# Second layer's attention in another step order, with the query product moved to the score banks

## The chip, the cores and the metric

The kernel runs on one core of one Trainium2 chip. The time is the device time of one execution in microseconds (us); of repeated executions the median is given. The engines are PE (TensorE, matrix multiply), DVE (VectorE), ACT (ScalarE), POOL (GpSimd) and SP, whose queue issues most DMAs. Each engine works through its own list in program order and waits on semaphores.

## The reference, cut to what matters

Two layers, each `x = x + attention(xn) * silu(experts(xn))`, over 16 sequences of 512 tokens with 16 heads. The change lies in the attention of the second layer:

```python
q, k, v = split(xn @ c_attn_w.T + c_attn_b)          # 16 heads of 8
q_lat, k_lat, v_lat = latent(q), latent(k), latent(v) # 8 -> 32, with bias
q_lat, k_lat = rope(q_lat), rope(k_lat)
q_for_k = q_lat @ wqk_w.T + wqk_b
att = softmax(causal(q_for_k @ k_lat.T * 32 ** -0.5))
y = (att @ v_lat) @ l2o_w.T + l2o_b
out = y.reshape(B, T, C) @ cproj_w.T + cproj_b
```

## The kernel before

The function `attend_latent` works in 64 **units**, one for each sequence (16) and group of 4 heads (4). A unit has four **steps**, kb0 to kb3, one for each block of 128 keys. Every engine's list is written out by hand, step by step, in a function `step`; a loop over the sequences repeats four units.

A unit's data pass through a pipeline several units long, so each step of unit u also holds work for later units. On PE:

- `scores`: the scores of unit u for the step's keys (four products at kb0 and kb1, two at kb2, one at kb3), into three PSUM banks `ps_s`. ACT takes the exponentials from there into `probs` (`weigh`), and POOL clears the upper triangle of the diagonal block (`affine_select`, which counts `selected`).
- `with_v`: `probs` times v, two steps later, into one bank `ps_o`. After the four steps ACT copies it out (`o_copied`), and PE turns it with four transposes (`turn_out`).
- `for_maxima`: the same scores with queries on the partitions, `LEAD` steps ahead, into four banks `ps_m`. DVE takes each row's maximum (`largest`). One unit has 1, 2, 4 and 4 such products for its four query blocks.
- When a unit's maxima are complete DVE splits them into a high and a low part (`split`: a cast, then a subtraction, which counts `m_split`); PE transposes the parts (`turn_m`), DVE copies them out (`leave_m`), and SP sends them by a DMA into two extra rows of q (`m_in`), from where the score product subtracts them. The first score product of a unit waits for that DMA.
- `project` (products z, ka, kb), five units ahead: DVE makes `z_mixed` and `k_mixed` of them (`mix_z`, `mix_k`, the rotation by angles). `make_q` is two products in full float32 from `z_mixed`; DVE adds the bias into `q_sum` (`leave_q`). `project_x` (q8, k8) comes once in four units, 7 units ahead.
- `q_sum` and `k_sum` (POOL) are split into high and low parts: ACT makes the high ones, POOL the low ones (`parts`, counted by `k_lo` and `q_lo`). SP then places them in `qk` with 12 DMAs (`place`, three units ahead).

SP's list in a unit: two loads of rows of `xn`; the 12 DMAs of `place`; the DMA of the maxima; the load of v; three loads of `x8`. POOL also sends two rows per unit to the experts' slots (`scatter`: two small copies, a wait, an indirect DMA).

The four `ps_m` banks are handed out in the order of the table `ORDER`: a product waits until DVE has drained the product four places before it.

```python
ORDER = [((7, "q8"), (LEAD, 0), (LEAD, 1), (4, "q"), (LEAD, 2), (LEAD, 3)),
         ((LEAD, 0), (LEAD, 1), (5, "ka"), (LEAD, 2), (LEAD, 3)),
         ((5, "z"), (LEAD, 0), (1, "turn"), (7, "k8")),
         ((5, "kb"), (LEAD, 0), (LEAD, 1), (-1, "out"))]
```

Of the kernel before, what the change touches and what calls it, by code (L numbers as in the profile page):

```python
# [34 lines left out]
TPB = SEQ // P  # L35
# [1821 lines left out]
def attend_latent(nc, L, w):  # L1857
# [9 lines left out]
    LEAD = 6  # L1867
# [7 lines left out]
    S_BASE = [0, 4, 8, 10]  # L1875
    S_UNIT = 11
    S_BATCH = GROUPS * S_UNIT
    S_BANKS = 3
    with ExitStack() as ctx:
# [89 lines left out]
        def m_items(qb):  # L1969
# [3 lines left out]
        ORDER = [((7, "q8"), (LEAD, 0), (LEAD, 1), (4, "q"), (LEAD, 2), (LEAD, 3)),  # L1973
                 ((LEAD, 0), (LEAD, 1), (5, "ka"), (LEAD, 2), (LEAD, 3)),
                 ((5, "z"), (LEAD, 0), (1, "turn"), (7, "k8")),
                 ((5, "kb"), (LEAD, 0), (LEAD, 1), (-1, "out"))]
# [19 lines left out]

        def s_item(b, offset, i):


            nb, g, kb, _, _ = at(b, offset)  # L2000
            place = S_UNIT * g + S_BASE[kb] + i
            if place >= S_BANKS:
                free = S_BATCH * nb + place - S_BANKS + 1
            else:
                last = max(p for p in range(S_BATCH) if p % S_BANKS == place)
                free = S_BATCH * (nb - 1) + last + 1
            return S_BATCH * nb + place, place % S_BANKS, free

        def s_before(b, offset):

            nb, g, kb, _, _ = at(b, offset)
            return S_BATCH * nb + S_UNIT * g + S_BASE[kb]

# [6 lines left out]
        with nc.Block() as block:  # L2020
            @block.sync
            def _(sp):
# [6 lines left out]
                def place(b, offset):  # L2029
# [3 lines left out]
                    if inside(u - GROUPS, UNITS):  # L2033
                        carried(sp, (k_lo, 1), *made, (s_mm, s_before(b, offset)))
                    else:
                        carried(sp, (k_lo, 1), *made)
# [6 lines left out]
                def step(b, offset):  # L2043
# [14 lines left out]
                    if kb == 2 and inside(u + 1, UNITS):  # L2058
                        mg = unit_at(b, offset, 1)[1]

                        sp.wait_ge(drained, item(b, offset, "turn")[0] + 1)
# [6 lines left out]
                    if kb == 3 and inside(xu, UNITS):  # L2068
# [9 lines left out]
                    if kb == 3:  # L2078
                        ob, og, ou = unit_at(b, offset, -1)
                        if og == GROUPS - 1 and inside(ou, UNITS):  # L2080

                            sp.wait_ge(drained, item(b, offset, "out")[0] + 1)
# [7 lines left out]
            def _(pool):  # L2090
# [28 lines left out]
                def step(b, offset):  # L2119
# [23 lines left out]
                    if kb >= TPB - 2 and inside(u, UNITS):  # L2143
                        scatter(nb, g, kb - (TPB - 2))
                    if inside(n, STEPS):

                        carried(pool, (exps, 1), (exps, s_before(b, offset + 1)))
# [10 lines left out]
            def _(act):  # L2158
                dispatch_act(act)

                def weigh(b, offset, i):

                    _, _, kb, n, _ = at(b, offset)
                    number, r, _ = s_item(b, offset, i)
# [7 lines left out]

                def step(b, offset):
# [5 lines left out]
                    for i in range(scores // 2):  # L2179
                        weigh(b, offset, i)  # L2180
                    if kb == 1 and inside(fu, UNITS):
                        act.wait_ge(summed, fu + 1)
# [3 lines left out]
                    if kb == 2 and inside(fu, UNITS):  # L2186
                        act.wait_ge(drained, item(b, offset - 2, "q")[0] + 1)
                        if inside(eu, UNITS):
                            act.wait_ge(qk_in[eg], 16 * LOADS * (eb + 1))
# [21 lines left out]
            def _(dve):  # L2211
# [63 lines left out]
                def leave_q(b, offset):  # L2275

                    u = unit_at(b, offset, 4)[2]
                    if not inside(u, UNITS):
                        return
# [349 lines left out]
```

## Time and profile before

| | us |
|---|---|
| median of 3 runs | 3103.35 (3100.64 to 3106.88) |
| profiled execution, its own time | 3101.58 |
| profiled execution, its span | 3099.7 |
| second layer's attention, first score product to last DVE instruction | 1724.7 to about 2604 |

In the profile every time is measured from the start of the span. PE's busy time counts matmuls whose ends are modelled, so two neighbours can overlap; what a product costs is read from its start to the next one's start.

### The profile page before, as it was taken

To read this page: it belongs to the slowest core of one execution; us is meant where nothing else is said; L and a number is where in the kernel's file an instruction comes from. 1 tells how busy PE (TensorE), PEld (TensorE's weight loads), DVE (VectorE), ACT (ScalarE), POOL (GpSimd) and SP (SyncE) were. 2 spreads that over 40 slices of the span, in tenths; PEclk is the share of its full clock that TensorE was granted. 3 is DMA by queue.
4 is the path that set the end of the run, shared out by engine and by line. 5 is a ranking of instruction groups with operands and counts; after the bars stand their busy time and mean duration, and the time that the engine had idled before them with its cause. 6 is when DMAs were issued, how large, how long until landed. Compare 5 with 4: busy or idle time off the path is not lost. (4 is left out here: it accounts for less than half of the span.)

```text
span 3099.7 us, 62557 instructions
## 1 busy us (share of the span) xinstructions
PE 2692.3 (87%) x15886; PEld 1845.8 (60%) x15886; DVE 1991.1 (64%) x4849; ACT 1378.8 (44%) x2189; POOL 1117.8 (36%) x1622
## 2 busy tenths in 40 slices
PE   3649999999999779999572899999999997999985
PEld 2424545545545369999561555555555555999974
DVE  2688888888888513221375778888788884333327
ACT  1316666666666512222350455545455554444431
POOL 1031111111111235540012566666666664554100
PEclk9969999999999989999755899999999999999995
DMA  6934444444444376662591777777777774777439
GB/s 221 272 79 72 71 75 70 72 67 74 71 74 71 72 254 213 212 192 71 165 297 47 166 173 168 173 171 173 171 173 167 174 173 129 228 230 225 127 94 281
DMA packets 517053, 465.58 MB, mean 150 GB/s; under 512 B 118416, under 2 KB 376304, under 8 KB 514672
## 3 DMA queue, kind: packets, MB, share of 16 engines
q1 hardware_dynamic: 471120, 396.42, 54.3%
q0 software_dynamic: 20000, 55.68, 5.0%
q10 hardware_dynamic: 25856, 12.59, 1.4%
q8 instruction: 33, 0.54, 0.1%
q14 instruction: 44, 0.36, 0.0%
HBM read 221.14 MB, written 115.41 MB: 109 GB/s over the span
## 5 line engine op out<-in xcount | busy, mean ns | idle before, releaser
L1539 DVE TENSOR_REDUCE d_maxima<-d_ps_m 128x1 f32<-128x512 f32 x1024 | 676.2, 688 | 106.3 <-PE d_ps_m L1612 96.3
L1504 ACT ACTIVATE d_probs<-d_ps_s 128x1024 f32<-128x1024 f32 x512 | 503.7, 1022 | 368.9 <-PE d_ps_s L1593 368.9
L2169 ACT ACTIVATE d_probs<-d_ps_s 128x512 f32<-128x512 f32 (+1 forms) x704 | 371.7, 562 | 412.0 <-PE d_ps_s L2369 404.1
L1612 PE MATMUL d_ps_m<-d_k,d_q 96*128 96x512 f32 x1024 | 397.6, 432 | 19.8 <-DVE d_ps_o L1520 19.3
L1018 PEld LDWEIGHTS c_ps_y<-c_down,c_hT 128*128 128x128 f32 x3328 | 404.7, 192 | 10.9
L1018 PE MATMUL c_ps_y<-c_down,c_hT 128*128 128x128 f32 x3328 | 405.5, 275 | 0.0
L1007 PE MATMUL c_ps_h<-c_xT,c_up 128*128 128x256 f32 x1664 | 399.8, 384 | 0.0
L1042 POOL DMA_INDIRECT routed<-c_y,c_tags x288 | 277.3, 963 | 286.7 <-DVE c_y L1117 213.3
L1472 POOL DMA_INDIRECT slots_in<-d_rows,d_index x128 | 124.0, 969 | 691.0 <-DMA d_rows<-xn 632.0
L1612 PEld LDWEIGHTS d_ps_m<-d_k,d_q 96*128 96x128 f32 x1024 | 195.9, 191 | 275.8 <-DVE d_maxima L1539 220.9
L2369 PE MATMUL d_ps_s<-d_qk 98*128 98x512 f32 (+3 forms) x1024 | 331.8, 376 | 31.0 <-DMA d_qk<-d_mT 30.9
L1593 PE MATMUL d_ps_s<-d_q,d_k 98*128 98x512 f32 x1024 | 332.7, 407 | 0.0
L2238 DVE CUSTOM_DVE_ANT_0 d_masked<-d_ps_m,mask 128x384 f32<-128x384 f32 (+1 forms) x512 | 297.2, 619 | 48.4 <-PE d_ps_m L2394 47.9
L1007 PEld LDWEIGHTS c_ps_h<-c_xT,c_up 128*128 128x128 f32 x1664 | 304.1, 193 | 33.8
L1628 PE MATMUL d_ps_o<-d_probs,d_v 128*9 128x512 f32 x2048 | 267.7, 594 | 33.5 <-ACT d_o L1513 32.9
L2394 PE MATMUL d_ps_m<-d_qk 96*128 96x128 f32 (+3 forms) x1024 | 283.2, 329 | 0.3 <-DVE d_q_sum L2282 0.3
L1070 ACT ACTIVATE c_hT<-c_ps_h,c_up 128x256 f32<-128x256 f32 x416 | 163.3, 475 | 225.9 <-PE c_ps_h L1007 225.9
L2369 PEld LDWEIGHTS d_ps_s<-d_qk 98*128 98x128 f32 x1024 | 175.5, 190 | 120.6 <-issue 67.9
L1065 ACT ACTIVATE c_hT<-c_ps_h 128x1024 f32<-128x1024 f32 x104 | 106.5, 1024 | 315.0 <-PE c_ps_h L1007 315.0
L1593 PEld LDWEIGHTS d_ps_s<-d_q,d_k 98*128 98x128 f32 x1024 | 185.4, 191 | 37.8 <-ACT d_probs L1504 2.2
L2394 PEld LDWEIGHTS d_ps_m<-d_qk 96*128 96x128 f32 x1024 | 187.3, 193 | 34.1 <-issue 18.4
L2149 POOL TENSOR_SCALAR_AFFINE_SELECT d_probs<-d_probs 128x512 f32<-128x512 f32 x256 | 163.3, 638 | 119.6 <-ACT d_probs L2169 116.9
(292 smaller groups left out, 3494.0 us busy)
## 6 DMA issues: line engine op xcount, KB each, us to landing
d_qk<-d_parts SPq DMA_DIRECT2D x768, 128.0 KB
c_down<-in_down SPq DMA_DIRECT2D x152, 256.0 KB, 2.9
d_x<-d_x_parts SPq DMA_DIRECT2D x192, 128.0 KB, 2.4
c_up<-in_up SPq DMA_DIRECT2D x76, 258.0 KB, 2.7
c_up<-in_up SPq DMA_DIRECT2D x76, 256.0 KB, 2.7
c_rows<-slots_in SPq DMA_DIRECT2D x144, 132.0 KB, 2.6
d_q<-q SPq DMA_DIRECT2D x128, 128.0 KB
d_rows<-xn SPq DMA_DIRECT2D x256, 64.0 KB, 2.4
```

The lines of the kernel that those rows point to most:

```text
L1007: mm = pe.matmul(ps_h[s][:, j * SLOTS:(j + 1) * SLOTS], up[:, i, j * P:(j + 1) * P], xT[:, s, :], start=True, stop=True)
L1018: mm = pe.matmul(out, hT[:, s, j, a * P:(a + 1) * P], down[:, i, j, :], start=(j == 0), stop=(j == FB - 1))
L1042: pool.indirect_dma_start(L.routed, bass.IndirectOffsetOnAxis(ap=tags[:, i, a, 0:1].bitcast(I32), axis=0), y[:, i, a, :], None).then_inc(r ...
L1504: act.activation(probs[:, offset % PROBS, 2 * pair:2 * pair + 2, 0:wide], pair_scores(kb, pair), ACT.Exp, scale=L.scale).then_inc(exps, 1)
L1539: dve.tensor_reduce(maxima[:, h, qb:qb + 1], ps_m[r][:, :], AX.X, ALU.max).then_inc(drained, 1)
L1593: mm = pe.matmul(out_ps, k[g][0:M_ROW + 2, h, kb * P:(kb + 1) * P], q[g][0:M_ROW + 2, h, first(kb):SEQ], start=True, stop=True)
L1612: mm = pe.matmul(bank[:, 0:wide], q[g][0:M_ROW, h, qb * P:(qb + 1) * P], k[g][0:M_ROW, h, 0:wide], start=True, stop=True)
L1628: mm = pe.matmul(ps_o[32 * h:32 * h + VC, first(kb):SEQ], v[:, g, kb, h, :], probs[:, offset % PROBS, h, 0:SEQ - first(kb)], start=(kb == ...
L2169: act.activation(probs[kb][:, i * heads:(i + 1) * heads, :], ps_s[r][:, 0:heads * wide].rearrange("p (h n) -> p h n", h=heads), ACT.Exp, s ...
L2238: dve.tensor_tensor_reduce(masked_scores[:, item(b, offset, i)[1], 0:width(qb)], bank[:, 0:width(qb)], w["mask"][:, SEQ - width(qb):SEQ], ...
L2369: mm = pe.matmul(ps_s[r][:, j * wide:(j + 1) * wide], k[g][0:M_ROW + 2, h, kb * P:(kb + 1) * P], q[g][0:M_ROW + 2, h, first(kb):SEQ], star ...
L2394: mm = pe.matmul(bank[:, j * wide:(j + 1) * wide], q[g][0:M_ROW, h, qb * P:(qb + 1) * P], k[g][0:M_ROW, h, 0:wide], start=qb >= 2, stop=j ...
```

## The change

Only the second layer's attention changes. `LEAD` goes from 6 to 8 steps, so the maxima of unit u+2 are taken during unit u, and step kb holds query block kb. Product z moves from kb2 to kb0, kb from kb3 to kb1, the transpose of the maxima from kb2 to kb0 (its DMA on SP from kb2 to kb1), k8 from kb2 to kb1, `turn_out` from kb3 to kb2, the split of the maxima from the end of kb1 to the end of kb3. On POOL the scatters go from kb2 and kb3 to kb1 and kb2, `K_LO` from kb1 to kb3, the `x_lo` pair from kb2 to kb0. The loads of `x8` go on SP from behind the load of v to ahead of it. `make_q` writes to a score bank, where ACT takes it out (`ACT.Identity` with the bias) in place of DVE.

```diff
-    LEAD = 6
+    LEAD = 2 * TPB
@@
-        ORDER = [((7, "q8"), (LEAD, 0), (LEAD, 1), (4, "q"), (LEAD, 2), (LEAD, 3)),
...
+        ORDER = [((7, "q8"), (LEAD, 0), (5, "z"), (1, "turn")),
...
@@
-                    if kb == 2 and inside(u + 1, UNITS):
+                    if kb == 1 and inside(u + 1, UNITS):
                         mg = unit_at(b, offset, 1)[1]
@@
                     if kb == 0 and inside(fu, UNITS):
 
-                        pool.wait_ge(drained, item(b, offset - 1, "kb")[0] + 1)
+                        pool.wait_ge(drained, item(b, offset + 1 - TPB, "kb")[0] + 1)
                         wait(pool, k_lo, fu)
                         pool.tensor_tensor(k_sum[:, :], k_mixed[:, 0, :], k_mixed[:, 1, :], ALU.add
                                            ).then_inc(summed, 1)
-                    if kb == 1 and inside(fu, UNITS):
-                        pool.wait_ge(k_hi, fu + 1)
-                        pool.tensor_tensor(parts[:, side, K_LO], k_sum[:, :], parts[:, side, K_HI], ALU.subtract
-                                           ).then_inc(k_lo, 1)
                     if kb == 2 and inside(fu, UNITS):
                         pool.wait_ge(q_hi, fu + 1)
                         pool.tensor_tensor(parts[:, side, Q_LO], q_sum[:, :], parts[:, side, Q_HI], ALU.subtract
                                            ).then_inc(q_lo, 1)
+                    if kb == 3 and inside(fu, UNITS):
+                        pool.wait_ge(k_hi, fu + 1)
+                        pool.tensor_tensor(parts[:, side, K_LO], k_sum[:, :], parts[:, side, K_HI], ALU.subtract
+                                           ).then_inc(k_lo, 1)
                     xb, xg, xu = unit_at(b, offset, 6)
-                    if kb == 2 and xg == 0 and inside(xu, UNITS):
+                    if kb == 0 and xg == 0 and inside(xu, UNITS):
@@
-                    if kb >= TPB - 2 and inside(u, UNITS):
-                        scatter(nb, g, kb - (TPB - 2))
+                    if kb in (1, 2) and inside(u, UNITS):
+                        scatter(nb, g, kb - 1)
@@
+                def leave_q(b, offset):
+
+                    u = unit_at(b, offset, 5)[2]
+                    if not inside(u, UNITS):
+                        return
+                    number, r = s_item(b, offset, "q")
+                    act.wait_ge(s_mm, number + 1)
+                    wait(act, q_lo, u)
+                    act.activation(q_sum[:, :], ps_s[r][:, :], ACT.Identity, bias=w["bqk"][:, 0:1]).then_inc(exps, 1)
@@
+                    if kb == 3:
+                        leave_q(b, offset)
@@
                     if kb == 1:
                         mix_k(b, offset, "ka")
+                    largest(b, offset, 1)
+                    if kb == 1:
+                        mix_k(b, offset, "kb")
+                        leave_x(b, offset, 1, "k8")
                     largest(b, offset, 2)
                     largest(b, offset, 3)
-                    if kb == 1:
+                    if kb == 2:
+                        leave_out(b, offset)
+                    if kb == 3:
                         split(b, offset)
```

The next pieces are PE's list around the transpose of the maxima (`d_m_parts` holds the split maxima, `d_maskr` the mask that opens a maxima product, `d_x` with `wzq` the product z). Before, from the last scores of kb2 on:

```order
L2369 MATMUL d_ps_s<-d_qk 128x256
L2435 REGISTER_ALU
L2439 MATMUL d_ps_o<-d_probs,d_v 9x512 [waits d_o_copied,d_selected]
L2439 MATMUL d_ps_o<-d_probs,d_v 9x512 x3
L2449 ISA
L60 REGISTER_ALU [waits d_m_split]
L2450 MATMUL d_ps_m<-ident,d_m_parts 32x128 [waits d_drained]
L60 REGISTER_ALU
L2369 MATMUL d_ps_s<-d_qk 128x128 [waits d_exps]
```

Of the change, from the first scores of kb0 on:

```order
L60 REGISTER_ALU
L2393 MATMUL d_ps_m<-d_maskr,d_identr 128x512 [waits d_drained]
L2396 MATMUL d_ps_m<-d_qk 128x128 x4
L60 REGISTER_ALU
L2371 MATMUL d_ps_s<-d_qk 128x512 [waits d_exps]
L2406 ISA
L60 REGISTER_ALU [waits d_x_in0]
L2409 MATMUL d_ps_m<-d_x,wzq 128x512 [waits d_drained]
L2452 ISA
L60 REGISTER_ALU [waits d_m_split]
L2453 MATMUL d_ps_m<-ident,d_m_parts 32x128 [waits d_drained]
L60 REGISTER_ALU
```

The wait for `m_split` stood behind the longest product with v; it now stands behind one maxima product, two score products and z, and the third score product of the unit is queued behind it.

POOL's list, from the last `affine_select` of one unit to that of the next step but one. Before:

```order
L2149 AFFINE_SELECT d_probs<-d_probs 128x512 [waits d_exps]
L2125 REGISTER_ALU
L2127 TENSOR_TENSOR d_k_sum<-d_k_mixed 128x512 [waits d_k_lo,d_drained]
L68 REGISTER_ALU
L2149 AFFINE_SELECT d_probs<-d_probs 128x4x128 [waits d_exps]
L2130 REGISTER_ALU
L2131 TENSOR_TENSOR d_parts<-d_k_sum,d_parts 128x512 [waits d_k_hi]
L68 REGISTER_ALU
L2149 AFFINE_SELECT d_probs<-d_probs 128x4x128 [waits d_exps]
```

Of the change, from the third step's `affine_select` on, in the unit that also makes the two `x_lo` parts:

```order
L2151 AFFINE_SELECT d_probs<-d_probs 128x4x128 [waits d_exps]
L2137 TENSOR_TENSOR d_parts<-d_k_sum,d_parts 128x512 [waits d_k_hi]
L68 REGISTER_ALU
L2151 AFFINE_SELECT d_probs<-d_probs 128x512 [waits d_exps]
L2127 REGISTER_ALU
L2129 TENSOR_TENSOR d_k_sum<-d_k_mixed 128x512 [waits d_k_lo,d_drained]
L2142 ISA
L2143 TENSOR_TENSOR d_x_parts<-d_x_made,d_x_parts 128x512 [waits d_x_hi]
L2142 REGISTER_ALU
L2143 TENSOR_TENSOR d_x_parts<-d_x_made,d_x_parts 128x512 [waits d_x_hi]
L68 REGISTER_ALU
L2151 AFFINE_SELECT d_probs<-d_probs 128x4x128 [waits d_exps]
```

The low part of k now stands directly ahead of the last `affine_select` and the sum k, so these three follow each other; in one unit of four the two `x_lo` subtractions follow them.

## Rows read from the trace of the kernel before

**Rows 1.** Busy us of PE, PEld, DVE, ACT, POOL; PEclk, DMA share, GB/s.
```profile
1807.20:2530.90 723.70, 687.24 (x4163) 408.51 (x4160) 590.13 (x1535) 378.01 (x754) 488.88 (x703) 1.00 0.74 172
```

**Rows 2.** The transpose of the maxima, once a unit, 1800 to 2500 us.
```profile
L2450 PE MATMUL d_ps_m<-ident,d_m_parts x50: 283/284/287, 1807.2 to 2489.7; 128*32 128x128 f32 x50
```

**Rows 3.** Chain of waits, 1800 to 2500 us: total us, times, longest.
```profile
PEld d_ps_m L2462 <- DVE d_maxima L2233: 32.2, 50, 0.6
PE d_ps_s L2369 <- DMA d_qk<-d_mT: 20.8, 37, 0.8
PE d_ps_o L2439 <- ACT d_o L2206: 4.3, 13, 0.3
```

**Rows 4.** PE in order of time, one unit: start, length, instruction.
```profile
2044.05 0.28 PE L2450 MATMUL d_ps_m<-ident,d_m_parts 128*32 128x128 f32 x1
...
2046.94 0.66 PE L2462 MATMUL d_ps_m<-ident,d_o 128*128 128x128 f32 x4
2048.22 0.49 PE L2369 MATMUL d_ps_s<-d_qk 98*128 98x512 f32 x1 [0.62 <-DMA d_qk<-d_mT]
...
2048.72 0.39 PE L2369 MATMUL d_ps_s<-d_qk 98*128 98x512 f32 x1
2048.95 0.34 PE L2394 MATMUL d_ps_m<-d_qk 96*128 96x384 f32 x1
...
2051.08 0.34 PE L2394 MATMUL d_ps_m<-d_qk 96*128 96x384 f32 x1
2051.34 0.62 PE L2439 MATMUL d_ps_o<-d_probs,d_v 128*9 128x256 f32 x8
2051.89 0.50 PE L2369 MATMUL d_ps_s<-d_qk 98*128 98x512 f32 x1
...
2057.58 0.28 PE L2450 MATMUL d_ps_m<-ident,d_m_parts 128*32 128x128 f32 x1
```

**Rows 5.** DVE in order of time, the end of a unit's maxima.
```profile
2055.85 0.68 DVE L2238 CUSTOM_DVE_ANT_0 d_masked<-d_ps_m,mask 128x512 f32<-128x512 f32 x1
...
2056.58 0.61 DVE L2290 CAST d_m_parts<-d_maxima 128x16 fp32r<-128x16 f32 x1
2057.23 0.17 DVE L2292 TENSOR_TENSOR d_m_parts<-d_maxima,d_m_parts 128x16 fp32r<-128x16 f32 x1
```

**Rows 6.** The cast of the maxima, 1800 to 2500 us: ns min/median/max.
```profile
L2290 DVE CAST d_m_parts<-d_maxima x50: 174/328/622, 1806.3 to 2488.4; 128x16 fp32r<-128x16 f32 x50
```

**Rows 7.** POOL in order of time, the same stretch.
```profile
2050.48 0.19 POOL L2109 COPY d_index<-slot 128x1 int32 x1
...
2052.66 0.64 POOL L2149 TENSOR_SCALAR_AFFINE_SELECT d_probs<-d_probs 128x512 f32<-128x512 f32 x1
2053.26 1.28 POOL L2127 TENSOR_TENSOR d_k_sum<-d_k_mixed 128x512 f32<-128x512 f32 x1
2054.49 0.63 POOL L2149 TENSOR_SCALAR_AFFINE_SELECT d_probs<-d_probs 128x512 f32<-128x512 f32 x1
...
2056.53 0.63 POOL L2149 TENSOR_SCALAR_AFFINE_SELECT d_probs<-d_probs 128x512 f32<-128x512 f32 x1
```

**Rows 8.** ACT in order of time, the same unit.
```profile
2051.28 0.60 ACT L2169 ACTIVATE d_probs<-d_ps_s 128x512 f32<-128x512 f32 x1 [1.37 <-PE d_ps_s L2369]
```

**Rows 9.** SP's queue in order of time: DMA issues.
```profile
2045.66 0.68 SPq L2063 DMA_DIRECT2D d_qk<-d_mT  x1
...
2051.14 7.65 SPq L2039 DMA_DIRECT2D d_qk<-d_parts  x12
```

**Rows 10.** PE in order of time at the end: first score products of units 59, 62 and 63.
```profile
2548.56 0.50 PE L2369 MATMUL d_ps_s<-d_qk 98*128 98x512 f32 x1 [0.42 <-DMA d_qk<-d_mT]
...
2580.87 0.50 PE L2369 MATMUL d_ps_s<-d_qk 98*128 98x512 f32 x1
...
2590.73 0.96 PE L2369 MATMUL d_ps_s<-d_qk 98*128 98x512 f32 x3 [1.09 <-DMA d_qk<-d_mT]
2596.66 0.66 PE L2369 MATMUL d_ps_s<-d_qk 98*128 98x128 f32 x4
```

More of the change, by code:

```diff
@@ L1995, in item, with last_score @@
             return PER_LOOP * (b - 1) + number, number % BANKS
-        def s_item(b, offset, i):
[L2000 to L2012, printed above, removed]
+        s_items = {}
+        for n in range(-AHEAD, STEPS + TPB):
+            for i in range(GH // HEADS_PER[n % TPB]):
+                if inside(n, STEPS):
+                    s_items[n, i] = len(s_items)
+            if n % TPB == TPB - 1 and inside(n // TPB + 5, UNITS):
+                s_items[n, "q"] = len(s_items)
+        S_LOOP = s_items[2 * PER_BATCH, 0] - s_items[PER_BATCH, 0]
+        assert S_LOOP % S_BANKS == 0
+        def s_item(b, offset, i):
+            if isinstance(b, int):
+                number = s_items[PER_BATCH * b + offset, i]
+                return number, number % S_BANKS
+            number = s_items[PER_BATCH + offset, i]
+            return S_LOOP * (b - 1) + number, number % S_BANKS
+        def last_score(b, offset):
+            return s_item(b, offset, GH // HEADS_PER[at(b, offset)[2]] - 1)[0]
         def width(qb):
@@ L2067, in step @@
                     xb, xg, xu = unit_at(b, offset, 6)
-                    if kb == 3 and inside(xu, UNITS):
+                    if kb == 1 and inside(xu, UNITS):
                         if inside(xu - GROUPS, UNITS):
@@ L2178, in step @@
                     scores = GH // HEADS_PER[kb] if inside(n, STEPS) else 0
-                    for i in range(scores // 2):
+                    for i in range(scores - scores // 2):
                         weigh(b, offset, i)
+                    if kb == 3:
+                        leave_q(b, offset)
                     if kb == 1 and inside(fu, UNITS):
+                        act.wait_ge(exps, s_item(b, offset - 2, "q")[0] + 1)
+                        if inside(eu, UNITS):
+                            act.wait_ge(qk_in[eg], 16 * LOADS * (eb + 1))
+                        act.activation(parts[:, side, Q_HI], q_sum[:, :], ACT.Copy).then_inc(q_hi, 1)
+                    if kb == 2 and inside(fu, UNITS):
                         act.wait_ge(summed, fu + 1)
@@ L2185, in step @@
                         act.activation(parts[:, side, K_HI], k_sum[:, :], ACT.Copy).then_inc(k_hi, 1)
[L2186 to L2189, printed above, removed]
-                        act.activation(parts[:, side, Q_HI], q_sum[:, :], ACT.Copy).then_inc(q_hi, 1)
-                    xb, xg, xu = unit_at(b, offset, 6)
-                    if kb == 1 and xg == 0 and inside(xu, UNITS):
-                        act.wait_ge(drained, item(b, offset - TPB + 1, "k8")[0] + 2)
+                    xb, xg, xu = unit_at(b, offset, 7)
+                    if kb == 3 and xg == 0 and inside(xu, UNITS):
+                        act.wait_ge(drained, item(b, offset - 2, "k8")[0] + 2)
                         if inside(xu - 1, UNITS):
@@ L2198, in step @@
                             act.activation(x_parts[:, X_HI[i], :], x_made[:, i, :], ACT.Copy).then_inc(x_hi, 1)
-                    for i in range(scores // 2, scores):
+                    for i in range(scores - scores // 2, scores):
                         weigh(b, offset, i)
@@ L2273, in leave_x @@
                     dve.tensor_copy(x_made[:, i, :], bank[:, :]).then_inc(drained, 2)
[L2275 to L2279, printed above, removed]
-                    bank = drain(b, offset, "q")
-                    wait(dve, q_lo, u)
-                    dve.tensor_scalar(q_sum[:, :], bank[:, :], w["bqk"][:, 0:1], None, ALU.add).then_inc(drained, 1)
                 def split(b, offset):
```

102 lines of the change are left out of this document (50 added, 52 removed).

## The prediction

> **What bounds the kernel now.** I read the stage first by the busy times of each engine in a long stretch of it. Between 1807 and 2531 us PE is busy 687 of 724 us (95%) at the full clock (1.00), DVE 82%, POOL 68%, ACT 52% [rows 1]. So PE is the engine to watch, but 95% by modelled ends does not say that it never waits. The transpose of the maxima comes once a unit and gives the period: 50 of them, the first at 1807.2 and the last at 2489.7, so 682.5 / 49 = 13.93 us a unit, or 55.7 us for the four units of a sequence [rows 2]. In the unit shown it is 13.53, from 2044.05 to 2057.58 [rows 4]; the unit with q8 and k8 is longer: 55.7 less three plain ones leaves 15.1 for it.
>
> Next come the waits. After `turn_out` at 2046.94 (0.66 long) the unit's first score product starts only at 2048.22: PE stood for 0.62 us until the DMA of the maxima had landed, and the product then held PE for 0.33 us to the next start, where the same width half a microsecond later takes 0.23 [rows 4]. Over 50 units this wait is 20.8 us of PE, and PE's weight loader waited 32.2 us ahead of `turn_out` for DVE to drain a bank [rows 3]. Taking 0.62 + 0.10 and about half a microsecond of the short bank waits from 13.53 leaves about 12.3 us of PE's own work in a unit. This is an estimate, and it is the floor under the change if nothing else binds.
>
> The third thing to see is a neighbour of DVE. The cast that opens the split of the maxima takes 0.17 us in some units and up to 0.62 in others [rows 6]. In the unit shown it starts at 2056.58 and ends at 2057.19 [rows 5]; POOL's `affine_select` runs from 2056.53 to 2057.16 [rows 7]. The cast ends 0.03 us after the POOL instruction that was running.
>
> **What the change removes and moves.** PE's products are the same ones, so their work stays at 12.3 us, and at 12.3 + 1.7 in the unit with q8 and k8 (15.1 less 13.5 is 1.6, and a little of q8 and k8 may lie under a wait now). The bias of the query product leaves DVE and costs ACT about 0.6, as an exponential of that width [rows 8]; ACT stands at 52%, and the copy lies at kb3, where ACT has only one more exponential, so I take it at nothing. If ACT had to wait there, the score bank would be held, and the third score product of the next unit would be late; there are some 2 us in hand for that (estimate).
>
> The DMA of the maxima now has three steps of time in place of one. On SP it stands behind the 12 DMAs of `place` (7.65 us), as before [rows 9]. These wait for `K_LO`, which POOL now makes at the end of kb3, so they start near the end of the unit before and end some 7.3 us into the unit; the maxima are issued then and land 2.5 us later (2045.66 to 2048.22 in the unit shown, 2.5 at most [rows 4, 9]), at about 9.8 of 13. That takes the wait of 0.72 us a unit away, and the short bank waits with it, since a step no longer asks DVE for a rotation right ahead of a maxima product.
>
> **Where the stall goes.** The transpose of the maxima is now fourth on PE after a unit's start. S stands for one score product: S 0.23, the maxima product with its mask 0.23 + 0.45, S 0.23, z 0.23 make 1.4 us. The last maxima product before stands directly ahead of the unit's first score. It ends about 0.17 into the unit; DVE starts 0.15 later and needs 0.68 [rows 5], so the cast is ready to start at about 1.04. Left alone it and the subtraction need 0.17 + 0.04 + 0.17, and the transpose would start at 1.5, next to no wait. But the list of POOL has `K_LO`, `affine_select` and the sum k one behind the other there. If the sum is running, the cast ends when the sum ends.
>
> That closes a ring through three engines, and its length is the unit's period:
>
> - POOL from the first `affine_select` of a unit to the end of the sum k of the next: four selects at 0.60 (2052.66 to 2053.26), `Q_LO` and `K_LO` at 1.23 each, as the sum (2053.26 to 2054.49), two scatters at 2.18 (2050.48 to 2052.66), the sum itself 1.28 [rows 7]: 2.40 + 2.46 + 4.36 + 1.28 = 10.50.
> - The cast ends 0.03 later, then 0.04 + 0.17 for the subtraction [rows 5]: 0.24.
> - Handover, transpose and start of the third score product: between 0.07 and 0.33; I take 0.25.
> - The third score product 0.23, the product with v of kb2 0.55 with 0.09 ahead of it (2051.08 to 2051.34 is 0.26, of which the maxima product is 0.17), the fourth score product 0.50 [rows 4], its exponential 0.04 + 0.60 [rows 8], handover to POOL 0.10: 2.11.
>
> Sum 13.10 us. PE fits in: 12.3, plus 0.25 for the first product with v, which waits for the copy of `ps_o` (now reached with only two short maxima products and a score pair ahead of it; it waited 0.3 at most before [rows 3]), plus 0.55 at the transpose. The sum k then runs from 0.2 to 1.5 us of the unit, and the cast's 1.04 lies inside, so the ring is consistent with itself. A plain unit is 13.1.
>
> In the unit with q8 and k8 PE reaches the transpose 0.86 later and does not wait: 12.3 + 0.25 + 1.7 = 14.2. In the unit after it the two `x_lo` subtractions follow the sum k at once. The trace has no subtraction of the split beside a POOL instruction. Its bounds: not held, and the unit is 12.9; held once by `x_lo`, 1.25 longer less what POOL's later start gives back, 13.9; cast and subtraction held by one each, 15.2. I take 13.9, since the cast next to it was held by exactly one instruction [rows 5, 7].
>
> The Trainium skill, page "SBUF — State Buffer", section "SBUF: two separate sides", says that DVE and POOL share one pair of ports under an exclusive lock, held for a whole instruction, and that DVE needs it in its two-port modes and with two SBUF inputs against a POOL instruction that reads SBUF. The cast's rows agree (0.61 against 0.17); that the subtraction, with two SBUF inputs, is held as well is shown by no row here. By the rule the unit is 13.9 or more; without it for the subtraction, 12.9, which would take another 15 us off the total.
>
> **The sum.** A sequence takes 13.1 + 14.2 + 13.9 + 13.1 = 54.3 us in place of 55.7: 1.4 less. Units 0 to 58 have the full content, 14.75 sequences: -20.7 us. At the end, unit 62 took 9.86 us (2580.87 to 2590.73), waiting 1.1 for the maxima; the last unit reached kb3 in 5.93 (2590.73 to 2596.66) [rows 10]. Without maxima and without that wait unit 62 should take 7.3: -2.5; units 59 to 61 (32.3 us now, 2548.56 to 2580.87) lose about 1. At the start the maxima of two units instead of one and a half come ahead of the first score, but that score waits for `place` of unit 2 on SP either way; I add 1.5. Together -22.7. The profiled execution took 3101.6, so 3079; the median of the runs is 1.8 higher, so **3080**.
>
> **The rivals.**
>
> *The port does not bind (22%).* The cast slips in between two POOL instructions and PE is the limit: 12.3 + 0.25 + 0.1 in plain units, 14.2 and 12.9 in the others: 52.4 a sequence, 3.3 less, 49 us over 14.75 sequences and 2 at the ends. SP speaks against going lower: from the issue of the maxima to the end of `place` it took 13.1 us (2045.66 to 2058.79 [rows 9]) with little waiting. That gives 3052.
>
> *The gain is eaten (20%).* POOL's ring is longer by 0.3 to 0.5 us: its second select has only about 0.2 us in hand behind the exponentials of kb1, and the scatter's wait of 0.87 lies in it twice. Then plain units take 13.5, as the shown unit does now, a sequence 55.4, and with 2 at the ends the time is 3092 to 3108, about 3098.
>
> *Slower (16%).* The same ring with a longer POOL part. A unit costs 13.93 now, so the ring decides when POOL's part grows by about 0.85 us, for instance when the select of kb1 waits that long for exponentials that stand behind k's and v's products and behind `q_hi` on ACT. At 1.2 us more, plain units take 14.3, the other two 14.3 and 14.6: 57.5 a sequence, +27 and the ends -2: 3128; at the point itself 3103.
>
> The forecast itself has 42%, with 3068 to 3092 as its own range. From the bounds (the floor at 3052, 6 lower if a unit's own work is 0.1 us less than estimated, and the eaten gain at 3108, 2 higher without the gain at the ends) the range is 3046 to 3110; it leaves out most of the slower case and a little of the first rival. A measurement of this kernel can tell about 0.2%, 6 us. The forecast and the first rival are faster by more; of the third case about a fifth is, the rest is no change, and the slower case holds a little of no change: faster 0.68, same 0.17, slower 0.15.
>
> **What would show it.** The period of the transpose of the maxima should be 13.1 in two units of four. The first score of a unit should no longer wait for the DMA of the maxima. PE should wait at the transpose for the subtraction on DVE, about 0.5 us, and the cast should take up to 0.6 and end with the sum k on POOL. After q8 and k8 the next unit should show the subtraction at about 1.4 us. POOL should have almost no idle time between the select of kb1 and the sum k. I would be wrong if the cast took 0.17 everywhere (first rival), or if POOL waited for ACT inside that stretch, or if PE waited for the copy of `ps_o` by more than 0.6 us.

## Result, and the profile after

The changed kernel takes 3142.57 us (median of 4 runs, 3140.31 to 3144.91); the kernel before, run beside it, 3102.51 (3100.64 to 3106.88). The ratio is 1.0127, with a 95% interval of 1.011 to 1.0145: **40 us slower**, where 23 us faster was forecast, and outside the range of 3046 to 3110. The profiled execution took 3142.19 us with a span of 3140.2, so it stands for the median.

Read first the same stretch as [rows 1]: busy time of PE, PEld, DVE, ACT and POOL, then the granted clock of PE, the DMA share and GB/s.

```profile
1807.20:2530.90 723.70, 666.57 (x3961) 393.80 (x3953) 567.09 (x1412) 401.64 (x767) 464.57 (x671) 0.96 0.70 163
```

PE did about 200 products fewer in the same time, is 92% busy where it was 95%, and its clock is 0.96 where it was 1.00. So PE waits for something, and then also runs slower. The starts of the transpose of the maxima (the turn), which gave the period in [rows 2] and [rows 4], say in which unit. The profile after, PE in order of time, turns alone; in brackets how long PE had been idle, and for whom:

```profile
2005.66 0.28 PE L2453 MATMUL d_ps_m<-ident,d_m_parts 128*32 128x128 f32 x1
...
2018.92 0.28 PE L2453 MATMUL d_ps_m<-ident,d_m_parts 128*32 128x128 f32 x1 [0.34 <-DVE d_m_parts L2297]
...
2032.94 0.28 PE L2453 MATMUL d_ps_m<-ident,d_m_parts 128*32 128x128 f32 x1 [0.18 <-DVE d_x_made L2287]
...
2049.25 0.28 PE L2453 MATMUL d_ps_m<-ident,d_m_parts 128*32 128x128 f32 x1 [2.66 <-DVE d_m_parts L2297]
...
2063.76 0.28 PE L2453 MATMUL d_ps_m<-ident,d_m_parts 128*32 128x128 f32 x1
```

The four intervals are 13.26, 14.02, 16.31 and 14.51 us; forecast were 13.1, 14.2, 13.9 and 13.1. The sequence takes 58.1 us in place of 54.3 (55.7 before). Two units are as forecast; the third, at whose end PE waits 2.66 us for the split, and the one behind it are not. Over the stretch of [rows 3] the waits of PE are these (total us, times, longest):

```profile
PE d_ps_m L2453 <- DVE d_m_parts L2297: 34.9, 24, 2.7
PE d_ps_o L2442 <- ACT d_o L2220: 14.5, 47, 0.3
```

The wait for the DMA of the maxima (20.8 us in [rows 3]) has gone, as forecast; a wait at the turn has come, of 2.7 us in one unit of four. What holds it is read in the lists of DVE and POOL in order of time, one sequence on:

```profile
2103.39 0.69 DVE L2252 CUSTOM_DVE_ANT_0 d_masked<-d_ps_m,mask 128x512 f32<-128x512 f32 x1 [0.49 <-PE d_ps_m L2396]
...
2104.12 2.85 DVE L2295 CAST d_m_parts<-d_maxima 128x16 fp32r<-128x16 f32 x1
2107.01 0.17 DVE L2297 TENSOR_TENSOR d_m_parts<-d_maxima,d_m_parts 128x16 fp32r<-128x16 f32 x1
...
2103.21 1.29 POOL L2129 TENSOR_TENSOR d_k_sum<-d_k_mixed 128x512 f32<-128x512 f32 x1
2104.47 2.47 POOL L2143 TENSOR_TENSOR d_x_parts<-d_x_made,d_x_parts 128x512 fp32r<-128x512 f32 x2
2110.53 0.64 POOL L2151 TENSOR_SCALAR_AFFINE_SELECT d_probs<-d_probs 128x512 f32<-128x512 f32 x1 [3.59 <-ACT d_probs L2171]
```

The cast of 128x16 numbers, 0.17 us by itself [rows 6], takes 2.85. It starts while POOL adds the sum k, and ends at 2106.97, 0.03 us after the second subtraction by `x_lo`: it was held by three POOL instructions in a row. Then POOL idles 3.59 us, for it waits for exponentials that stand behind the turn. The last thing to see is PE's clock ahead of, in and behind this wait (columns as in the first row above):

```profile
2100.00:2103.95 3.95, 3.95 (x21) 1.88 (x20) 2.75 (x8) 2.38 (x5) 3.93 (x5) 1.00 0.37 88
2103.95:2107.31 3.36, 0.69 (x4) 0.25 (x4) 3.16 (x4) 0.84 (x2) 2.99 (x3) 1.00 0.87 200
2107.31:2111.00 3.69, 3.69 (x16) 2.25 (x17) 2.19 (x4) 1.58 (x3) 0.47 (x1) 0.54 0.91 206
```

After the wait PE is granted 0.54 for 3.7 us, mostly the lower of its two levels (1.2 of 2.4 GHz). The fourth interval, which holds such a stretch, is 14.51 and not 13.26: 1.25 us more. The same follows each of the twelve waits of this length between 1850 and 2520 us; behind one of them the slow stretch is longer, and the interval 16.98.

### The profile page after: what moved, and what is told of

Its sections match the earlier page's. It is cut to its first block and busy times, and to the rows that moved or that the text cites. A ratio compares the mean times of both kernels' runs of the same rounds, so it can differ in the third digit from the quotient of the medians.

```text
span 3140.2 us, 62476 instructions
## 1 busy us (share of the span) xinstructions
PE 2713.0 (86%) x15886; PEld 1854.2 (59%) x15886; DVE 1995.6 (64%) x4785; ACT 1433.0 (46%) x2253; POOL 1111.7 (35%) x1622
## 5 line engine op out<-in xcount | busy, mean ns | idle before, releaser
L2171 ACT ACTIVATE d_probs<-d_ps_s 128x512 f32<-128x512 f32 (+1 forms) x704 | 381.3, 561 | 307.6 <-PE d_ps_s L2371 304.2
L2371 PE MATMUL d_ps_s<-d_qk 98*128 98x512 f32 (+3 forms) x1024 | 299.8, 366 | 0.4 <-ACT d_probs L2171 0.3
L2396 PE MATMUL d_ps_m<-d_qk 96*128 96x128 f32 (+3 forms) x1024 | 293.2, 369 | 0.4 <-DVE d_k_mixed L2266 0.2
L2396 PEld LDWEIGHTS d_ps_m<-d_qk 96*128 96x128 f32 x1024 | 179.1, 199 | 129.1 <-DVE d_maxima L2252 58.3
L2442 PE MATMUL d_ps_o<-d_probs,d_v 128*9 128x512 f32 (+3 forms) x2048 | 192.7, 449 | 21.2 <-ACT d_o L2220 20.0
```

Source lines behind the costliest of these rows:

```text
L2171: act.activation(probs[kb][:, i * heads:(i + 1) * heads, :], ps_s[r][:, 0:heads * wide].rearrange("p (h n) -> p h n", h=heads), ACT.Exp, s ...
L2371: mm = pe.matmul(ps_s[r][:, j * wide:(j + 1) * wide], k[g][0:M_ROW + 2, h, kb * P:(kb + 1) * P], q[g][0:M_ROW + 2, h, first(kb):SEQ], star ...
L2396: mm = pe.matmul(bank[:, j * wide:(j + 1) * wide], q[g][0:M_ROW, h, qb * P:(qb + 1) * P], k[g][0:M_ROW, h, 0:wide], start=qb >= 2, stop=j ...
```

## Experiments

Two theories stood at the start. **A**, the port: the split waits for POOL's instructions, and that is what PE waits for. **B**, POOL's chain: 2.5 us more of POOL's work cost 2.5 us wherever they stand. Some expectations also name **C**: the loss lies in the rest of the new order. All edits but one (b1) are made to the changed kernel, whose 3142.6 is the time to compare with; ratios are to the kernel before. Where the intervals of two runs overlap, the difference between them is not shown.

| Run | us | Ratio to before, 95% |
|---|---|---|
| e1, pair by `x_lo` behind the select | 3142.81 | 1.0099 to 1.0133 |
| e2, cast on ACT | 3133.78 | 1.0075 to 1.0108 |
| e3, sum k behind the select | 3132.59 | 1.0071 to 1.0105 |
| e4, turn late | 3138.98 | 1.0090 to 1.0124 |
| f3, pair waits for the split | 3092.78 | 0.9959 to 0.9981 |
| f1, sum and pair wait for the split | 3091.90 | 0.9945 to 0.9975 |
| f2, f1 and turn late | 3091.11 | 0.9953 to 0.9974 |
| f4, f3 and turn late | 3077.80 | 0.9908 to 0.9943 |
| f5, f4 and `o` copied earlier | 3082.89 | 0.9920 to 0.9953 |
| b1, kernel before, pair beside the split | 3107.38 | 1.0013 to 1.0032 |
| g1, pair ahead of the sum k | 3111.52 | 1.0013 to 1.0036 |

**e1.** The block of the pair moves from ahead of the `affine_select` of kb0 to behind it.

```diff
-                    if kb == 0 and xg == 0 and inside(xu, UNITS):
-                        for i in range(2):
...
                                            ).then_inc(selected, 1)
+                    if kb == 0 and xg == 0 and inside(xu, UNITS):
+                        for i in range(2):
...
```

> Only the two subtractions by x_lo change place: on POOL behind the select of key tile 0 instead of ahead of it. Theory A (the port): the 16 long units (16.31 us) are long because the cast of the maxima waits for the sum k and both subtractions by x_lo in one piece (2.84 us), so that PE waits 2.67 us at the turn and then runs 3.6 us at half the clock. Then the cast falls to the 0.3 to 0.5 us of the other units, the four units take about 13.3 + 13.3 + 14.0 + 13.5 = 54 us instead of 58.1, and the time is about 3142.6 - 16 x 4.1 = 3077 us. Theory B (POOL's chain of work is as long wherever the 2.5 us stand): the unit keeps 13.1 + 2.5 = 15.6 us, only the stretch at half the clock may go, and the time is 3110 to 3135 us. Theory C (the loss lies in the rest of the new order: the wait for the copy of o, the query product in the score banks): no change, 3142 us.

Nothing came of it: 3142.81. The cast of that unit is short now (0.40 us, its interval 13.87), but one unit later DVE and POOL read so:

```profile
2063.30 1.16 DVE L2295 CAST d_m_parts<-d_maxima 128x16 fp32r<-128x16 f32 x1
2064.50 1.77 DVE L2297 TENSOR_TENSOR d_m_parts<-d_maxima,d_m_parts 128x16 fp32r<-128x16 f32 x1
...
2063.15 1.27 POOL L2137 TENSOR_TENSOR d_parts<-d_k_sum,d_parts 128x512 fp32r<-128x512 f32 x1
2064.38 0.62 POOL L2146 TENSOR_SCALAR_AFFINE_SELECT d_probs<-d_probs 128x512 f32<-128x512 f32 x1
2064.98 1.25 POOL L2129 TENSOR_TENSOR d_k_sum<-d_k_mixed 128x512 f32<-128x512 f32 x1
```

POOL is late by the pair until the unit's end, and what was behind it there (`K_LO`, select, sum k) now covers the next split. This time the subtraction is held too, by 1.6 us. The long interval is now 15.46 us, near B's 15.6, and the lower clock follows it again (0.67 over 4.8 us). The time itself missed both A's 3077 and B's 3110 to 3135; C had it (no change), and is answered by f3. The rows show the hold of A, and that POOL's length counts as in B: both are needed, as the section on the prediction says.

**e2.** ACT makes the cast; DVE keeps the subtraction behind it.

```diff
+                    act.wait_ge(drained, item(b, offset, GH - 1)[0] + 1)
+                    act.activation(m_parts[:, 0].bitcast(F32R), maxima[:, :, :], ACT.Copy).then_inc(m_hi, 1)
...
-                    dve.wait_ge(drained, item(b, offset, GH - 1)[0] + 1)
-                    dve.tensor_copy(m_parts[:, 0].bitcast(F32R), maxima[:, :, :]).then_inc(m_hi, 1)
                     dve.wait_ge(m_hi, mu + 1)
...
```

> Only the cast to F32R of the maxima changes: ScalarE makes it, at the end of key tile 3, and VectorE keeps the subtraction behind it. Theory A: ScalarE's copy isn't held by POOL; if only the cast is, PE's wait at the turn is under 0.4 us in all four units, these take 12.5 to 13.2 us each (52 us), and the time is about 3142.6 - 16 x 6 = 3046 us. A rival within A: the subtraction by which VectorE follows is held in the cast's place; then the wait at the turn stays about 2.7 us once in four units, and the time 3142 us or above. Theory B (POOL's chain): no change in the long unit, 3135 to 3145 us. Theory C: 3142 us.

9 us less; the rival within A, which had 3142 or above, missed that the plain units gain 0.25 us (13.0). ACT's cast is not held, the subtraction is in its place, as the rival within A had it:

```profile
2046.62 0.22 ACT L2181 ACTIVATE d_m_parts<-d_maxima 128x16 fp32r<-128x16 f32 x1 [0.55 <-DVE d_maxima L2262]
...
2046.87 2.58 DVE L2305 TENSOR_TENSOR d_m_parts<-d_maxima,d_m_parts 128x16 fp32r<-128x16 f32 x1 [0.28 <-ACT d_m_parts L2181]
...
2045.70 1.28 POOL L2129 TENSOR_TENSOR d_k_sum<-d_k_mixed 128x512 f32<-128x512 f32 x1
2046.94 2.47 POOL L2143 TENSOR_TENSOR d_x_parts<-d_x_made,d_x_parts 128x512 fp32r<-128x512 f32 x2
```

The same 16 numbers a partition, two inputs in SBUF, 0.17 us elsewhere. By the Trainium skill, page "SBUF — State Buffer", section "SBUF: two separate sides", DVE and POOL lock one port pair against each other, a subtraction with two SBUF inputs among them, and ACT has its own; these rows agree with both. That it is the port which holds DVE is the page's account; the rows show who waits, and until when.

e2 also shows what the clock costs. Of its twelve waits of 2.4 to 2.5 us at the turn, two are followed by no slow stretch (the wait before 2049.58: granted 1.00 over the next 3.7 us), and the next interval is 13.0 us; behind the ten others it is 14.4 or 15.4.

**e3.** The sum k moves behind the select of kb0 (as the pair in e1); the pair stays.

> Only the sum k changes place: on POOL behind the select of key tile 0; the two subtractions by x_lo stay ahead of it. Theory A: in the three units without x_lo nothing holds the cast, PE's wait at the turn (0.12 to 0.3 us) goes, and they take 12.7 to 13.0 us; in the unit with x_lo the cast is still held, by 2.5 us in place of 2.84, so it takes about 16 us. 16 x (3 x 0.4 + 0.3) = 24 us less: 3118 us, if the sum doesn't hold something else of VectorE's later. Theory B: POOL's chain has the same length, 3142 us. Theory C: 3142 us.

10 us less, not 24. In the long unit the cast takes 0.34 and the subtraction 1.19, PE waits 1.17 us, and the interval is 15.56; here no stretch at the lower clock follows (granted 1.00 over the next 3.8 us), as in nine of twelve sequences; in the other three one does. The plain units do not gain: 13.2 to 14.0. What the sum no longer holds ahead of the turn it holds behind it, one step on, as DVE's first product for k may not be overwritten before the sum has read it. DVE's waits from 1800 to 2500 us:

```profile
DVE d_k_mixed L2266 <- POOL d_k_sum L2152: 58.8, 48, 1.3
```

**e4.** The turn moves to the end of PE's step kb0.

```diff
                         project(b, offset, "z")
-                        turn_m(b, offset)
                         scores(b, offset, 2)
                         with_v(b, offset - LAG)
                         scores(b, offset, 3)
+                        turn_m(b, offset)
```

> Only PE's turn of the maxima changes place: to the end of key tile 0's step, behind the third and fourth score product and a product with v, 1.5 us of work that then stands ahead of the wait. The cast is held as before. Theory A: the wait of 2.67 us falls to about 1.2 us and the short waits of the other units (0.1 to 0.3) to nothing; the exponentials behind it are no longer late, so the chain over POOL loses the turn altogether. 16 x (1.5 + 3 x 0.2) = 34 us less, 3109 us, and if the stretch at half the clock goes too (1.7 us each), 3082 us. Theory B (POOL's chain through its selects): unchanged, as the chain doesn't lead over the turn: 3135 to 3142 us. Theory C: 3142 us.

4 us less, with an interval that overlaps that of the changed kernel: no gain is shown, where A had 34 or 60 us. The time lies in B's range; the rows show why A's gain did not come. One unit of four is freed and takes 12.65, but the hold grew: the select's exponentials no longer stand behind the turn, so the select joins the burst.

```profile
2049.62 3.44 DVE L2295 CAST d_m_parts<-d_maxima 128x16 fp32r<-128x16 f32 x1
...
2048.71 1.29 POOL L2129 TENSOR_TENSOR d_k_sum<-d_k_mixed 128x512 f32<-128x512 f32 x1
2049.96 2.49 POOL L2143 TENSOR_TENSOR d_x_parts<-d_x_made,d_x_parts 128x512 fp32r<-128x512 f32 x2
2052.41 0.62 POOL L2151 TENSOR_SCALAR_AFFINE_SELECT d_probs<-d_probs 128x512 f32<-128x512 f32 x1
2052.99 0.18 POOL L2111 COPY d_index<-slot 128x1 int32 x1
```

Again the cast ends (2053.06) 0.03 us after the last of them, the select, here with the short copies behind it already begun. PE waits 2.06 us, and then has 0.61 of its clock over 4.6 us and 0.50 over the next 3.0: two long intervals, 15.6 and 15.8.

**f3.** POOL waits for the split ahead of the pair, which so falls into the 3.6 us in which POOL waits for exponentials.

```diff
                     if kb == 0 and xg == 0 and inside(xu, UNITS):
+                        if inside(u + 1, UNITS):
+                            pool.wait_ge(m_split, u + 2)
                         for i in range(2):
```

> One wait is added: before the pair of subtractions by x_lo, POOL waits for the split of the maxima, so that the pair stands behind the cast and the subtraction by it, in the 3.5 us that POOL otherwise spends waiting for the first exponentials. The sum k stays as it is. Theory A, as the last four runs have sharpened it (POOL's pieces that follow each other without a gap hold the cast, and hold the subtraction behind it just as well; POOL's own length isn't the limit): the cast in the unit with x_lo falls from 2.84 to about 0.4 us, the subtraction stays at 0.18, the wait of PE from 2.67 to about 0.2 us, and the stretch at half the clock behind it goes. The four units take 13.3 + 13.3 + 14.0 + 13.6 = 54.2 us in place of 58.1, and the time is 3142.6 - 16 x 3.9 = 3080 us. Theory B (2.5 us more of POOL's work in the chain cost 2.5 us wherever they stand): the select of key tile 0 comes later by them, the unit keeps 15.5 us, and the time is 3130 us or more. Theory C (the rest of the new order): 3142 us.

**50 us less** than the changed kernel with one added wait, and less than the kernel before. DVE and POOL in that unit:

```profile
2028.15 0.42 DVE L2297 CAST d_m_parts<-d_maxima 128x16 fp32r<-128x16 f32 x1
2028.60 0.17 DVE L2299 TENSOR_TENSOR d_m_parts<-d_maxima,d_m_parts 128x16 fp32r<-128x16 f32 x1
...
2027.23 1.29 POOL L2129 TENSOR_TENSOR d_k_sum<-d_k_mixed 128x512 f32<-128x512 f32 x1
2028.95 2.52 POOL L2145 TENSOR_TENSOR d_x_parts<-d_x_made,d_x_parts 128x512 fp32r<-128x512 f32 x2 [0.42 <-DVE d_m_parts L2299]
2031.42 0.63 POOL L2153 TENSOR_SCALAR_AFFINE_SELECT d_probs<-d_probs 128x512 f32<-128x512 f32 x1
```

The select follows the pair at once, so the pair fills the gap and little more. The four intervals are 13.39, 13.23, 14.01 and 13.87: 54.5 us a sequence, near the 54.3 of the forecast. B and C are out as the whole of the cause. Of the 13 us to the expected 3080 some 4 are the 0.3 us more a sequence; the rest was not traced step by step, but in the last units the turn still waits for DVE, 4.6 us in five times. One of these has no pair in it: `K_LO`, select and sum k alone hold the cast (1.40) and the subtraction (1.77) from 2503.75, PE waits 1.95 us and is then granted 0.50 to 0.55 over 10.5 us, and the two intervals are 15.54 and 16.78.

**f1 and f2.** The wait stands ahead of the sum k as well; f2 has e4's edit too.

> The added wait stands ahead of the sum k, so that both the sum and the pair by x_lo come behind the split in every unit. Theory A: cast and subtraction take 0.18 us each everywhere, PE's wait at the turn is 0.1 us or less, and the units take 13.0 + 13.0 + 13.7 + 13.5 = 53.2 us (the 13.01 and 13.7 are those of the run with the cast on ScalarE, where the hold was short): 3142.6 - 16 x 4.9 = 3064 us. What speaks against: the sum k ends 1.3 us later and the pair by x_lo then lasts to about 4 us behind the split; if the select of key tile 0, or the first k product that VectorE may not write before the sum is read, then waits for POOL, each unit gives back 0.3 to 0.6 us and the time is 3090 us. Theory B: 3130 us or more. Theory C: 3142 us.

> As the run in which the sum k and the pair by x_lo wait for the split, and the turn of the maxima at the end of key tile 0's step too. Theory A: with nothing held, and 1.5 us of products between the last maxima and the turn, the units take the 12.65 us that the run with the late turn had in its undisturbed unit, 13.4 with the q8 and k8 products: 12.65 + 12.65 + 13.4 + 13.4 = 52.1 us, and the time is 3142.6 - 16 x 6.0 = 3047 us. Against: the exponentials of key tile 0 come earlier with the late turn (in that run the select followed at once), so that POOL's sum, pair and select are now the later ones; then the unit with x_lo keeps up to 2 us of its excess: 3080 us. Theory B: 3120 us or more. Theory C: 3139 us.

3091.90 and 3091.11, not to be told from f3. f1 is near its lesser outcome of 3090, f2 11 us above its own of 3080, and both by another wait than those expected. `K_LO` comes later on POOL, `place` waits for it on SP (in the unit with the pair its issues start 12.5 us behind the turn, in f3 11.3), and the load of v stands behind `place` (23.4 against 22.1). The first maxima product waits for that load. PE's waits in f1, 1800 to 2500 us:

```profile
PE d_ps_m L2395 <- DMA d_v<-v: 13.7, 18, 1.1
```

**f4 and f5.** f4 is f3 with e4's late turn. f5 is f4 with ACT's copy of `o` ahead of the last exponential of kb1.

> The changed kernel with the pair by x_lo waiting for the split, and the turn at the end of key tile 0's step; the sum k stays at its place. Theory A: the sum holds the cast by 0.3 to 0.5 us in each unit, but the 1.5 us of products ahead of the turn cover that, and the sum is early enough for the copies of q and k rows that came too late in the two runs where it waited (PE stood 1.1 to 2 us once in four units there). The units take 12.65 + 13.4 + 13.4 + 13.0 = 52.5 us against 54.5 with the early turn: 3092.8 - 16 x 2.0 = 3061 us. Against: with the early exponentials the select of key tile 0 can stand behind the pair and the rows still be late by 1.3 us in one unit of four; then 3085 us. Theory B: POOL's chain was the limit there, 3092 us.

> As the run with the waiting pair and the late turn, and ScalarE copies o ahead of the last exponential of key tile 1 in place of behind it. PE's wait of 0.30 us for that copy at the first product with v of each unit (64 units, 19 us in all) goes if the copy is what it waits for: 19 us less than the run beside it. The last exponential of key tile 1 ends 0.6 us later in exchange; the select of key tile 1 and what POOL does behind it come 0.6 us later too, and if they are on the path the gain is gone: no change against the run beside it.

f4 takes 3077.80, the best median: 25 us less than before, between A's two outcomes (3061 and 3085). The cast takes 0.30 to 1.28 us, and the wait at the turn is gone but for one; its PE waits, 1800 to 2500 us:

```profile
PE d_ps_o L2444 <- ACT d_o L2222: 16.0, 52, 0.3
PE d_ps_m L2395 <- DVE d_z_mixed L2278: 4.3, 12, 0.4
PE d_ps_m L2395 <- DMA d_v<-v: 3.0, 7, 0.9
PE d_ps_m L2455 <- DVE d_m_parts L2299: 0.3, 1, 0.3
```

The units take 13.0 to 13.9, not the 12.65 hoped for. f5 takes the 16.0 us away and gains nothing: its median is 5 us above f4's, with intervals that overlap. In place of that wait PE waits 11.2 us for DVE and 11.9 us for the load of v. The last exponential, the select and all of POOL behind it come 0.6 us later, and casts of 0.9 to 1.35 us show it.

**b1.** In the kernel before, the pair stands ahead of the select of kb1, next to the old place of the split, in place of kb2.

```diff
-                    if kb == 2 and xg == 0 and inside(xu, UNITS):
+                    if kb == 1 and xg == 0 and inside(xu, UNITS):
```

> The kernel before, with one edit: on POOL the pair by x_lo stands in key tile 1 behind the subtraction by the high part of k, in place of key tile 2; there the split of the maxima follows. Nothing of the new order is in it. Theory A (the port): POOL's piece of work then covers the split: in one unit of four the cast or the subtraction by it is held by 1.5 to 3 us where it was held by 0.3 to 0.45, the turn of the maxima behind it comes as much later, and the time rises by 16 x (1.2 to 3) = 20 to 50 us, to 3122 to 3150 us. If the pair happens to end before the cast is due, nothing changes: 3103 us, and the trace shows the cast free. Theory B and C (the new order's chain is what costs): the pair costs the same wherever it stands in the old order, 3103 us, with the cast held in the trace.

5 us more, not 20 to 50. In one unit of four the cast takes 0.53 and the subtraction 1.20, where [rows 5] have 0.61 and 0.17; in the other units the cast is free (0.17). PE's wait at the turn is 0.5 us at most:

```profile
PE d_ps_m L2450 <- DVE d_m_parts L2292: 7.1, 13, 0.5
```

So the mechanism is in the old order too, but there products stand between the last maxima and the turn that cover most of it.

**g1.** On POOL, first the pair, then the sum k; all three still ahead of the select.

> The changed kernel with only the order of POOL's three pieces turned round: first the pair by x_lo, then the sum k. It asks which ends of a POOL instruction let a waiting VectorE instruction in: in the runs so far it came in 0.03 us behind the end of the first piece in three kernels, and in others only behind the whole burst, which had the sum k in it each time. If an end that borders on the sum is what shuts it out: the cast comes in between the two subtractions (about 0.3 us), and the subtraction by it is held by the second of them and the sum together (about 2.4 us); the wait at the turn is 2.6 us as before and the time 3140 us. If every end lets in what waits unless it came during the sum: cast 0.3, subtraction 1.2 us, the wait at the turn about 1.4 us, the long unit 15 us, and the time 3142.6 - 16 x (1.3 + up to 1.7 of clock) = 3095 to 3122 us.

3111.52, in the range of the second case: the cast takes 0.40, the subtraction 1.18.

```profile
2037.29 0.40 DVE L2295 CAST d_m_parts<-d_maxima 128x16 fp32r<-128x16 f32 x1
2037.73 1.18 DVE L2297 TENSOR_TENSOR d_m_parts<-d_maxima,d_m_parts 128x16 fp32r<-128x16 f32 x1
...
2036.35 2.51 POOL L2137 TENSOR_TENSOR d_x_parts<-d_x_made,d_x_parts 128x512 fp32r<-128x512 f32 x2
2038.81 1.28 POOL L2143 TENSOR_TENSOR d_k_sum<-d_k_mixed 128x512 f32<-128x512 f32 x1
```

The cast came in between the two pieces by `x_lo`, and the subtraction of the split between the second of them and the sum. Three kernels that differ only in when POOL's burst meets the split form a series: split held to 3.06 us in all (2104.12 to 2107.18), 3142.6 us; to 1.62, 3111.5; to 0.62, 3092.8.

## Why the prediction was wrong

**The ring was right.** In a plain unit POOL's list after reads:

```profile
2008.05 0.64 POOL L2151 TENSOR_SCALAR_AFFINE_SELECT d_probs<-d_probs 128x512 f32<-128x512 f32 x1 [2.77 <-ACT d_probs L2171]
...
2017.26 1.28 POOL L2129 TENSOR_TENSOR d_k_sum<-d_k_mixed 128x512 f32<-128x512 f32 x1
2021.28 0.64 POOL L2151 TENSOR_SCALAR_AFFINE_SELECT d_probs<-d_probs 128x512 f32<-128x512 f32 x1 [2.73 <-ACT d_probs L2171]
```

From the first select to the end of the sum it has no idle time but the 0.87 that belongs to each scatter: 2018.54 - 2008.05 = 10.49 us, forecast 10.50. The whole ring is 2021.28 - 2008.05 = 13.23, forecast 13.10. The unit with q8 and k8 costs 14.02 (14.2), the wait for the copy of `o` 14.5 / 47 = 0.31 (0.25), and the wait for the DMA of the maxima is gone. ACT's copy of the query product was not tried alone; no row of PE's waits names it.

**The step that failed** is the unit with the `x_lo` pair: "held once by `x_lo`, 1.25 longer less what POOL's later start gives back, 13.9; cast and subtraction held by one each, 15.2. I take 13.9, since the cast next to it was held by exactly one instruction". It took 16.31. One cast, held by one instruction, was taken as a measure of how long a hold can be; in that row [rows 5, 7] the select ended at 2057.16 and POOL's next instruction wasn't ready:

```profile
2057.54 1.28 POOL L2135 TENSOR_TENSOR d_parts<-d_q_sum,d_parts 128x512 fp32r<-128x512 f32 x1 [0.38 <-ACT d_parts L2190]
```

In the changed kernel three stood ready one behind the other, and the cast waited for all of them. The upper bound, 15.2 with cast and subtraction held by one each, was not wide enough either. Since the split is the only way from POOL's sum to the turn, everything of POOL that holds it is a part of the ring: the pair belonged there with its full 2.5 us. That also explains e1, where the pair stood in the gapless part of the ring, and f3, where it stands in the longest stretch in which POOL is idle, and costs next to nothing.

**A smaller term of the same unit was left out of the sum**, though "the gain is eaten" had named it: the exponentials of kb1. POOL's list there, below PE's k8, which the change moved ahead of the last scores of kb1:

```profile
2036.30 1.02 PE L2418 MATMUL d_ps_m<-xT,wck 128*128 x2
...
2035.26 0.63 POOL L2151 TENSOR_SCALAR_AFFINE_SELECT d_probs<-d_probs 128x512 f32<-128x512 f32 x1 [3.48 <-ACT d_probs L2171]
...
2038.70 0.62 POOL L2151 TENSOR_SCALAR_AFFINE_SELECT d_probs<-d_probs 128x512 f32<-128x512 f32 x1 [0.69 <-ACT d_probs L2171]
...
2045.15 1.28 POOL L2129 TENSOR_TENSOR d_k_sum<-d_k_mixed 128x512 f32<-128x512 f32 x1
2046.40 2.47 POOL L2143 TENSOR_TENSOR d_x_parts<-d_x_made,d_x_parts 128x512 fp32r<-128x512 f32 x2
```

The select of kb1 waits 0.69 us for exponentials, whose scores ACT waits 1.28 us for behind k8 (0.45 in a plain unit), so the way from the first select to the end of the sum takes 11.17 us where it took 10.49. The ring of a plain unit, this 0.68 and 2.44 for the pair make 13.23 + 0.68 + 2.44 = 16.35, against 16.31. f3 has the same wait (0.66), and its unit takes 13.86 with nothing held by the pair, where the forecast had 12.9 for that and 13.9 with one hold. That f3 agrees with the 13.9 is luck. No run moves k8 alone.

**What no case held** is the clock: behind each wait of 2.7 us PE ran for some 3.7 us at about half of it, 1.25 us on the next unit. In the forecast's order the differences are +0.16, -0.18, +2.41 and +1.4 us, 3.8 a sequence, 56 us over 14.75 sequences. The ends make up the rest: forecast 2 us less, measured 6 more. Up to the first product with v of the fifth unit the start costs 1.3 (1791.9 against 1790.6; 1.5 forecast); from unit 59 to the last product with v the end costs 3.2 where 3.5 were to be won, and 1.6 more come behind it. At the end the 4.8 us of waits for the DMA of the maxima are gone, but PE waits 4.5 us at the turn there, and 3.3 for copies of `o` (1.1 before).

Of the rivals, "slower" had the right sign and only a small part of the cause: POOL's part of the ring grew by waiting for exponentials of kb1 not in every unit, but by 0.69 us in the long one and 0.48 in the one behind it; the larger part came in one of four through the hold. With the holds out of the way (f3) the sequence is 54.5 us, near the forecast's 54.3, and the first rival, 52.4, was not reached even by f4 (53.7).

## What to carry to other kernels

A short VectorE instruction that PE waits for can be as long as the burst of GpSimd work it falls into, so count every instruction that stands ready behind the one running, and not the one that held it in some earlier row. Moving the burst elsewhere in a gapless list only moves the hold; what helped was to make GpSimd wait for the short instruction and to run its work in the time in which it would idle anyway. Then put the engine's own products between the short work and the point that needs it.

## What the runs showed of the hardware

Whether a held DVE instruction gets in between two POOL instructions that follow each other depends on something these runs do not settle. In g1, in e3 and in the unit of e1 in which the cast met `K_LO`, it came in some 0.03 us behind the end of the one it had met, though the next had begun. In the changed kernel, e2 and e4 it met the sum k and came in only behind the whole burst of three or four; the end of the first `x_lo` piece, which let it in in g1, did not do so there. In e1's second row it met a select and was held over the sum k as well. All cases that were shut out have the sum k as the first or second instruction; why is open.

PE's granted clock fell behind all twelve waits of 2.6 to 2.7 us of the changed kernel between 1850 and 2520 us (to 0.54 over 3.7 us in the one shown) and behind all twelve of 2.0 to 2.1 us in e4. It fell behind ten of twelve waits of 2.4 to 2.5 us in e2, and behind three of twelve of 1.2 us in e3 (0.55 to 0.71 over some 3.7 us). So the length of the wait alone does not decide it; what does is open. In the changed kernel a slow stretch adds 1.25 us to the next unit, beside the wait of 2.66 itself.
